# Products into an unread bank, in the layer norms, routing and gate blocks of a four-layer network

### What does this kernel compute?

```python
for l in range(4):                      # x: 4 x 512 tokens, 128 features
    # shift, scale and gate of both halves come from silu(c) @ wmod
    h = layernorm(x) * scale_a + shift_a
    x = x + gate_a * attention_l(h)     # l=0, 3: 16 heads of 64; l=1: latent; l=2: gated scan
    h = layernorm(x) * scale_f + shift_f
    x = x + gate_f * experts_l(h)
...
# experts: gate logits, top k of E, weights by softmax; sum of weight * expert
gate_logits = xf @ gate_w + gate_b
top_vals, top_idx = jax.lax.top_k(gate_logits, TOP_K)
top_w = jax.nn.softmax(top_vals, axis=-1)
# E = 8, 8, 15 (with a shared one), 64
```

### What was edited?

`keep_warm` issues products of the bf16 identity with the first 512 bf16 columns of a constant tile, into a bank that nothing reads. It waits for nothing.

```diff
+def keep_warm(core, pe, bank, count):
+
+    for _ in range(count):
+        pe.matmul(bank, core.ident_bf[:], core.own_tile[:].bitcast(BF16)[:, 0:S], start=True, stop=True)
...
 # layer_norm
             @block.tensor
             def _(pe):
                 for b in range(B):
+                    keep_warm(core, pe, idle_bank[:], 4 if b else 12)
                     ln.transpose(pe, b)
+                keep_warm(core, pe, idle_bank[:], 4)
...
 # route
             @block.tensor
             def _(pe):
+                keep_warm(core, pe, idle_bank[:], 6)
                 pe.wait_ge(*loaded(16 if gate_b is None else 32))
                 for t in range(NT):
                     mm = pe.matmul(ps[:, t, :], source[:, t * P:(t + 1) * P], gw[:], start=True, stop=True)
                 mm.then_inc(full.sem, 1)
+                keep_warm(core, pe, idle_bank[:], 40)
...
 # gate_rows
                     for q in range(Q):
                         mm = pe.transpose(t_ps[0:E, b, q * P:(q + 1) * P], core.g[:, 0:E, b * Q + q], core.ident[:])
                     mm.then_inc(turned.sem, 1)
+                keep_warm(core, pe, idle_bank[:], 16)
```

More of the change, by code:

```diff
@@ L288, in layer_norm @@
         ps = ctx.enter_context(nc.psum_tensor(f"ln_ps_{layer}{half}", [P, 2, S], F32))
+        idle_bank = ctx.enter_context(nc.psum_tensor(f"ln_idle_{layer}{half}", [P, S], F32))
         ln = LayerNorm(core, layer, half, ps, tmp("ln_xn", [P, NT, P]), tmp("ln_small", [P, LN_SMALL]))
@@ L1286, in route @@
         ps = ctx.enter_context(nc.psum_tensor(f"logits_ps{layer}", [P, NT, E], F32))
+        idle_bank = ctx.enter_context(nc.psum_tensor(f"route_idle{layer}", [P, S], F32))
         g = core.g if chosen is None else None
@@ L1468, in gate_rows @@
         t_ps = ctx.enter_context(nc.psum_tensor(f"g_t_ps_{layer}", [P, B, S], F32))
+        idle_bank = ctx.enter_context(nc.psum_tensor(f"gate_idle{layer}", [P, S], F32))
         with nc.Block() as block:
```

### What did one profiled run look like?

One profiled execution on the slowest core, in us unless ns is written; L12 is line 12 of the kernel. 1 busy time (PEld: TensorE's weight loads), 2 busy tenths in 40 slices (PEclk: granted clock), 3 DMA queues, 4 the chain that ended last, 5 costly groups with the idle time before them and its releaser, 6 DMA issues. The chain is left out here.

```text
span 2375.7 us, 32985 instructions
## 1 busy us (share of the span) xinstructions
PE 1933.9 (81%) x10196; PEld 1259.3 (53%) x10196; DVE 1646.1 (69%) x3039; ACT 1227.3 (52%) x2166; POOL 969.9 (41%) x1601
## 2 busy tenths in 40 slices
PE   5999999985999599975999974599699999964162
PEld 4655555543777244433777762488455555533161
DVE  4778777755999366645999964599777777755032
ACT  3666666634788345543555543255566666631020
POOL 4466666642221323322112100133467777740515
PEclk8999999996999689886999976699799999985585
DMA  4122332232110000002111000244123333320262
GB/s 145 14 27 27 30 32 28 27 23 77 61 64 14 9 1 1 1 1 83 42 56 38 18 0 7 78 140 139 30 22 33 34 35 32 32 21 1 79 198 59
DMA packets 121004, 104.77 MB, mean 44 GB/s; under 512 B 23868, under 2 KB 103415, under 8 KB 120695
## 3 DMA queue, kind: packets, MB, share of 16 engines
q1 hardware_dynamic: 117528, 94.61, 20.5%
q0 software_dynamic: 3328, 8.33, 1.2%
HBM read 74.36 MB, written 11.80 MB: 36 GB/s over the span
## 5 line engine op out<-in xcount | busy, mean ns | idle before, releaser
L760 ACT ACTIVATE probs_t<-p_ps 128x512 f32<-128x512 f32 (+3 forms) x512 | 258.3, 517 | 214.8 <-PE p_ps L636 198.6
L826 DVE TENSOR_REDUCE neg_max<-s_ps 128x1 fp32r<-128x512 f32 (+3 forms) x512 | 296.5, 579 | 70.1 <-PE s_ps L619 43.5
L1719 DVE TENSOR_TENSOR a_low_e<-weighed_e,a_high_e 128x512 fp32r<-128x512 f32 (+1 forms) x324 | 257.4, 795 | 0.3
L650 PE MATMUL o_ps<-probs_t,v 128*64 128x512 f32 (+3 forms) x1024 | 234.4, 537 | 2.4 <-POOL probs_t L512 2.2
L80 PE MATMUL up_ps<-h_high_e,w_high_e 128*128 128x512 f32 (+1 forms) x520 | 209.8, 403 | 20.6 <-DVE h_low_e L1743 19.2
L1660 ACT CAST a_high_e<-weighed_e 128x512 fp32r<-128x512 f32 (+1 forms) x324 | 199.2, 615 | 41.9 <-DVE weighed_e L1714 41.4
L632 PE MATMUL p_ps<-q_parts,k_parts_a 128*128 128x512 f32 (+3 forms) x512 | 216.4, 423 | 0.0
L1446 POOL TENSOR_TENSOR w_high_e<-w_slot_e,zeros 128x256 fp32r<-128x256 f32 (+3 forms) x49 | 63.1, 1289 | 365.9 <-PE up_ps L82 213.2
L82 PE MATMUL up_ps<-h_high_e,w_low_e 128*128 128x512 f32 (+1 forms) x520 | 207.0, 398 | 0.0
L81 PE MATMUL up_ps<-h_low_e,w_high_e 128*128 128x512 f32 (+1 forms) x520 | 206.7, 398 | 0.0
L616 PE MATMUL s_ps<-k_parts_a,q_parts 128*128 128x512 f32 (+3 forms) x512 | 184.4, 360 | 11.8 <-DVE z_inverse L840 11.6
(11 more groups left out here) (333 smaller groups left out, 4516.6 us busy)
## 6 DMA issues: line engine op xcount, KB each, us to landing
g_slot_e<-g_rows SPq DMA_DIRECT2D x66, 512.0 KB, 3.8
h_feat<-z_inverse SPq DMA_DIRECT2D x512, 32.0 KB, 2.8
slots_in<-zeros SPq DMA_DIRECT2D x16, 256.0 KB, 4.4
wq_slot<-l_wq SPq DMA_DIRECT2D x64, 64.0 KB, 2.3
wk_slot<-l_wk SPq DMA_DIRECT2D x64, 64.0 KB, 2.0
w_slot_e<-l_w SPq DMA_DIRECT2D x16, 256.0 KB, 2.9
se_xb<-slots_in SPq DMA_DIRECT2D x16, 256.0 KB, 3.7
se_w<-l_w SPq DMA_DIRECT2D x16, 256.0 KB, 3.7
```

The costliest lines, as they stand in the source:

```text
L650: mm = pe.matmul(o_ps[half(h), g % 2, seen(c)], core.v[:, batch(g) * Q + c, f:f + DV], pt[:, j % 4, c, seen(c)], start=c == 0, stop=c == Q ...
L760: act.activation(pt[:, j % 4, i, seen(i)], p_ps[:, i % 2, seen(i)], ACT.Exp).then_inc(probs.sem, 1)
L826: dve.tensor_reduce(nm[:, j % 2, i:i + 1], s_ps[:, i % 2, 0:keys(i)], AX_X, ALU.max, negate=True)\
L1719: dve.tensor_tensor(a_lo[:, u % 4, :], a_f[:, u % 4, :], a_hi[:, u % 4, :].bitcast(F32), ALU.subtract)\
```

### How long did it take before?

| | |
|---|---|
| median of 3 runs | 2372.89 us (2370.61 to 2373.16) |
| profiled execution | 2377.69 us, span 2375.7 us |
| mean granted TensorE clock | 0.887 |
| busy: PE, DVE, ACT, POOL | 81%, 69%, 52%, 41% |

### What was expected?

The changed blocks were taken to wait on VectorE, ScalarE and transfers, with TensorE's clock mattering but not its limit. Savings summed to about 15 us, less 3 for products in the way: 12 saved, predicted 2361 us, range 2350 to 2371.

### What happened to the run time?

About level: a run takes 0.23% less time than it did.

The changed kernel took 2368.16 us against 2374.44 us (medians of 20 runs each), 6.3 us less: ratio 0.9977, 95% interval 0.9968 to 0.9986. It is faster, by about half of the 12 us that were forecast. In a second set of runs, on one chip, it took 2369.93 against 2377.43 us, ratio 0.9964 (0.9947 to 0.9982).

The account below looks back on a forecast made before the run.

Parts of the forecast that it names:

- none of these blocks is bound by TensorE's throughput: Layer norms wait on VectorE and ScalarE, routing on a serial VectorE chain, the gate block on ScalarE copies and two transfers.
- twelve products in the idle time before the transposes of a layer norm: In each layer norm, twelve products fit the 6.50 us of idle and, as a dense run, should raise TensorE's clock.
- the clock mostly holds through the short gaps up to the logits: Routings 1 to 3: clock mostly held, partly lost waiting for gate weights; logits 2.5 us shorter each, 7.5 in all.
- Routing of layer 0: The 40 trailing products take 9.1 us, ending at 566.1 against the VectorE chain's earlier 566.67; only 0.6 us gained.
- Gate blocks: Transposes pace the copies over 3.57 us; 1.0 us saved each, 3.0; the 16 products hide behind the ending store and load.
- Layer norms: The last ScalarE step waited 0.56 us; 0.3 us saved in each of six layer norms, 1.8.
- RMS norms and the experts' first products: These also began at TensorE's lower clock level; 2 us saved together.
- The way to slower: Clock stays low, products cost about 0.45 us, 40 outlast all VectorE chains: about 2440 us; slower by over 0.2%: 0.06.
- The 3 us that I set aside for products in the way: Taken off the sum of about 15 us for added products delaying other work, leaving 12 us saved.

### Why the forecast had the direction and the means right and the size twice too large

**Main cause.** The gain is TensorE's high clock in small blocks that other engines wait for: the logits of routing fell from 7.0 us to between 4.0 and 6.9, and the transposes of the expert weights in the gate blocks from 3.57 to between 1.91 and 3.05. About half of what it could be was lost, mainly because in layers 0 to 2 TensorE idled 1.6 to 3.2 us between the six leading products and the logits, waiting for the gate weights. The clock fell at the start of the logits or during them. In two traces of the changed kernel they took 5.0 and 5.8 us in layer 0, 6.4 and 6.8 in layer 1, and 6.1 and 6.3 in layer 2, against 7.0 before. With that wait filled by more of the same products they took 3.74 us in all three layers, and the kernel took 2363.1 us, 14.3 less than the kernel before on that chip, where the change as made gained 7.5. The intervals of these two medians overlap; the lengths of the blocks do not rest on them: routing and gate blocks of layers 0 to 2 took 82.0 us in all, against 88.7 and 91.2 with the change as made.

**That none of these blocks is bound by TensorE's throughput: right.** 400 more products left the time shorter. I also expected twelve products in the idle time before the transposes of a layer norm to raise the clock. It did rise in the first of the six norm blocks, between 541 and 543 us (0.88 in that window, 1.00 after), behind twelve products that took 4.90 us. The Trainium skill, "TensorE: Matmul & The Clock Gate", section "What's actually happening", says that "the default state is throttled, and activity releases the throttle"; the trace agrees, with 0.50 from 536 to 541 us and 1.00 from 543 to 548.

**That the clock mostly holds through the short gaps up to the logits: this step failed.** On it I gave 2.5 us, 7.5 in all, to the logits of layers 1 to 3. Measured over the two traces of the changed kernel: 0.6 and 0.2, 0.9 and 0.7, 3.1 and 0.2; a mean near 1. The term of 7.5 us was too large by some 4.7. In layers 1 and 2 it is the wait for the gate weights that cost it. In layer 3 there was no such wait: the six leading products ran right up to the logits, but themselves began at the low clock in one trace, with the clock rising 0.8 us into the logits (4.04 us), and in the other it was low again before them (6.93 us). Whether more leading products would have saved layer 3's logits was not tried. The range could hold the measured time because it had room for such a loss, not because the size was known. The Trainium skill, "TensorE: Matmul & The Clock Gate", section "HAM oscillation — how this bites in real kernels", tells of a kernel whose waits for transfers put the clock back before every burst; here the clock was not back down at once but fell around the start of the logits or during them, after waits of 2.5 to 3.2 us in layers 0 and 1, and with the waits filled it stayed high to the end of the logits.

**Routing of layer 0: its cost was priced too low.** The 40 products behind the logits were to take 9.1 us and end 0.6 us before the point where the chain of small VectorE instructions had ended so far, a gain of 0.6. They started later, behind logits of 5.0 us and not 4.2, and took 10.84 us, as the first ones ran at the low clock, 0.43 us each and not 0.23. The block waited for them and became 1.7 us longer on average (20.2 and 19.8 us against 18.4 and 18.2). With 20 products there, it was 17.6 us. Against the forecast this is 2.3 us.

**Gate blocks: right within their size.** Forecast 3.0 us for three, from quicker transposes. From first transpose to the experts' first cast the blocks took 5.6, 5.6 and 10.5 us in one trace of the changed kernel and 5.6, 7.3 and 10.7 in the other, against 7.1, 7.1 and 11.3 or 11.0 before: 3.5 and 1.6 us less than the mean of the two traces before.

**Layer norms: the mechanism right, the gain slightly more.** Forecast 1.8 us from quicker transposes, measured 0.46 us in each of six, 2.8 us. With the products in the norms alone the kernel gained 2.0 us of 2377.4, and its interval (0.9983 to 1.0005) includes none.

**RMS norms and the experts' first products: about right, but by one term.** The forecast gave them 2 us together. The sums of squares in the two RMS norms took 6.99 and 5.73 us in one trace of the changed kernel, 6.98 and 6.99 in the other, against 7.0 before: 0.6 on average. The first products of the experts did start at the high clock, and in layer 1 that lasted: the 48th cast `a_low_e` on VectorE came 113.9 and 114.3 us after the experts' first cast, against 115.5 and 116.1 before. With products in the norms alone it came after 115.4 us, and in the three other runs that had products in the gate blocks after 113.8. The gain is 1.7 us. In layers 0 and 2 the same interval was as before within 0.4 us.

**The way to slower: didn't happen.** It was that the clock stays low throughout, so that 40 products take 18 us and outlast the VectorE chain in every routing. Where products did meet the low clock, they cost 0.43 us each, as feared, but at most a dozen of the 40 did in the two traces of the changed kernel.

Block by block the forecast sum of 15 us becomes about 9: 2.8 for the logits of layers 1 to 3, minus 1.7 for routing of layer 0, 2.6 for the gate blocks, 2.8 for the layer norms, 0.6 for the RMS sums and 1.7 for the experts of layer 1. The 3 us that I set aside for products in the way are already in those blocks. The medians say 6.3 and 7.5; what makes up the difference isn't shown, and it is smaller than what a stage without added products varies by (layer 3's experts took 75.2 and 71.6 us in two traces of the kernel before).

The 14.3 us between the two profiled spans are not the change's: two traces of the same changed kernel have spans of 2361.4 and 2372.6 us.

### To carry to other kernels

Filler work (products whose result nobody reads) has to reach right up to the product that matters; look for the wait that is left between filler and work, by the releaser of that product, and size the filler by that wait. Look also at the clock under the filler itself: in layer 3 six products led right up to the logits, but ran at least in part at the low clock, and the logits still took 4.0 and 6.9 us. Price filler behind the work at the low clock too, and let it end before the chain that ends the block: 40 products (10.8 us) outlasted a chain of 6.7 us, 20 (6.3 us) did not. Judge such a change by the length of the blocks and by repeated runs, as two profiles of the same kernel differed by more than the change brought.

### What was new about the hardware?

- Clock changes fell at other points of the work in each execution: layer 3's logits took 4.04 us in one trace of the changed kernel and 6.93 in another, and in the kernel before 7.09 in both. The Trainium skill, "TensorE: Matmul & The Clock Gate", section "What's actually happening", says that the number of products at the low clock differs from run to run of one kernel; these two traces agree in so far as the clock in the same products differed.
- Two stretches in which the profile shows TensorE busy throughout came out differently. In the kernel before, 6.99 us of logits, with PE and weight loads both busy, stayed at 0.50 to their end, while in the changed kernel the clock rose within the 4.90 us of the twelve products ahead of the transposes. Entered at the high clock, with no wait ahead, the same logits ran through at 1.00 for 3.74 us, and the clock was low right behind them in all three layers where this was done.
- The length of the idle wait alone did not decide how much of the high clock the logits kept: after a wait of 1.63 us they took 6.14 us, after 2.01 us 4.39, after 2.90 us 5.01 and after 3.23 us 6.80. Even after 4.20 us of idle time, with products in the norms alone, the first 0.9 us of the logits ran at the high clock.
